# A rounding constant subtracted inside TensorE's transposes, and a centring moved from ScalarE to GpSimd

### What is the reference?

```python
def quant_dequant_act_1x128(x):      # the weight (ctx) has the same with 128x128 blocks
    xb = x.reshape(E, M, K // BLK, BLK)
    amax = jnp.max(jnp.abs(xb), axis=-1, keepdims=True)
    safe = jnp.maximum(amax, ACT_EPS)
    q = (xb * (FP8_MAX / safe)).astype(jnp.float8_e4m3fn)
    return (q.astype(jnp.float32) * (safe / FP8_MAX)).reshape(E, M, K)

xq = quant_dequant_act_1x128(_layernorm(x))
wq = quant_dequant_weight_128x128(ctx)
x = x + jnp.tanh(g_xattn[0]) * jnp.einsum('emk,enk->emn', xq, wq)
```

### What was edited?

The context is rounded in three VectorE instructions in place of four: `less_c` holds minus the constant, in bf16, `val_c` becomes value plus constant, and the transposes are two matmuls by an identity that accumulate in PSUM, one of `val_c` (f32), one of `less_c` (bf16). ScalarE evicts f32 columns where it evicted bf16 ones. For batches one to three the mean is subtracted from x by GpSimd, with a tensor_tensor add whose second operand is a broadcast column; ScalarE keeps batch zero.

```diff
--- before.py
+++ after.py
@@ -147,7 +147,7 @@
     w = sb(st, "w", [P, INNER * KB], F32)
     ternaries = [w[:, c * INNER:c * INNER + INNER // 2].bitcast(F16) for c in range(KB)]
     val_c = early.mstg[:, 0:TPB * D].rearrange("p (t d) -> p t d", d=D)
-    round_c = early.kv[:].rearrange("p h c -> p (h c)").bitcast(BF16).rearrange("p (t d) -> p t d", d=D)
+    less_c = early.kv[:].rearrange("p h c -> p (h c)").bitcast(BF16).rearrange("p (t d) -> p t d", d=D)
     val_x = [keep[:].rearrange("p t c -> p (t c)").bitcast(F32).rearrange("p (t d) -> p t d", d=D), sb(st, "val_x1", [P, TPB, D], F32)]
     magic = spare[:].rearrange("p (t d) -> p t d", d=D)
     ctxT, xT = ([sb(st, name, [P, KB, S], F32)[:], t[:].rearrange("p h k s -> p (h k s)").bitcast(F32).rearrange("p (k s) -> p k s", s=S)]
@@ -180,7 +180,6 @@
     pst = ps(st, "pst", [P, D], F32)
     pw0 = ps(st, "pw0", [P, D], F32)
     tp = [pair[:, n * S:(n + 1) * S] for pair in (pair0, pair1) for n in range(2)]
-    tpb = [t.bitcast(BF16)[:, 0:S] for t in tp]
     p_sum = pw0[:, 0:1]
 
     QUARTET = 4
@@ -346,13 +345,24 @@
                     v = val_x[b % 2][:, t, :].rearrange("p (k i) -> p k i", i=P)
                     nc.gpsimd.tensor_tensor(v, v, spread(dq_x[b % 2][:, t * KB:(t + 1) * KB], P), ALU.mult).then_inc(s_deq, 1)
 
+            def centre(b):
+
+                pool.wait_ge(s_veps, b + 1)
+                need(pool, s_turn, 2 * KB * (b - 1))
+                for t in range(TPB):
+                    ins = nc.gpsimd.tensor_tensor(val_x[b % 2][:, t, :], x[:, b * TPB + t, :], neg_mean[:, t:t + 1].broadcast_to([P, D]), ALU.add)
+                ins.then_inc(s_centred, 1)
+
             ln_power(0)
             ln_power(1)
+            centre(1)
             weight_scale(0)
             whole_values(0)
             ln_power(2)
+            centre(2)
             whole_values(1)
             ln_power(3)
+            centre(3)
 
             chain = Chain(pool, b_pool)
 
@@ -437,7 +447,6 @@
             def centre(b):
 
                 act.wait_ge(s_veps, b + 1)
-                need(act, s_turn, 2 * KB * (b - 1))
                 for t in range(TPB):
                     ins = nc.scalar.activation(val_x[b % 2][:, t, :], x[:, b * TPB + t, :], ACT.Identity, bias=neg_mean[:, t:t + 1])
                 ins.then_inc(s_centred, 1)
@@ -454,6 +463,7 @@
 
             def scale_x(b):
                 act.wait_ge(s_scale, 2 * b + 2)
+                act.wait_ge(s_centred, b + 1)
                 v = val_x[b % 2]
                 for t in range(TPB):
                     for k in range(KB):
@@ -468,7 +478,7 @@
                     act.wait_ge(s_turn, n + 1)
                     for t in range(TPB):
                         q, seg = slice(t * P, (t + 1) * P), t * KB + k
-                        ins = nc.scalar.mul(ctxT[b % 2][:, k, q], tpb[n % TURNS][:, q], dq_ctx[b % 2][:, seg:seg + 1])
+                        ins = nc.scalar.mul(ctxT[b % 2][:, k, q], tp[n % TURNS][:, q], dq_ctx[b % 2][:, seg:seg + 1])
                     ins.then_inc(s_evac, 1)
 
             def columns_x(b, t0=0, t1=TPB):
@@ -496,7 +506,6 @@
 
             columns_ctx(0)
             mean(0)
-            centre(1)
             scale_ctx(1)
             columns_x(0)
             scale_x(1)
@@ -504,7 +513,6 @@
 
             columns_ctx(1)
             ternary(0, 1)
-            centre(2)
             scale_ctx(2)
             ternary(0, 2)
             columns_x(1)
@@ -512,7 +520,6 @@
             ternary(0, 3)
 
             columns_ctx(2)
-            centre(3)
             scale_ctx(3)
             abs_sum(1)
             columns_x(2)
@@ -568,7 +575,9 @@
                     n = 2 * KB * b + k
                     need(pe, s_evac, n - TURNS + 1)
                     for t in range(TPB):
-                        mm = nc.tensor.transpose(tpb[n % TURNS][:, t * P:(t + 1) * P], round_c[:, t, k * P:(k + 1) * P], identb[:])
+                        q, columns = slice(k * P, (k + 1) * P), tp[n % TURNS][:, t * P:(t + 1) * P]
+                        nc.tensor.matmul(columns, val_c[:, t, q], ident[:], start=True, stop=False)
+                        mm = nc.tensor.matmul(columns, less_c[:, t, q], identb[:], start=False, stop=True)
                     mm.then_inc(s_turn, 1)
 
             def turn_x(b, t0=0, t1=TPB):
@@ -729,11 +738,14 @@
                                         of_token, ALU.mult).then_inc(s_scale, 1)
 
             def quantise_ctx(b):
+
                 dve.wait_ge(s_scaled, 2 * b + 1)
                 need(dve, s_quant, 2 * b)
                 need(dve, s_turn, 2 * KB * (b - 1) + KB)
-                round_e4m3(val_c.rearrange("p t (k i) -> p (t k) i", i=P), msegs,
-                           round_c[:].rearrange("p t (k i) -> p (t k) i", i=P)).then_inc(s_quant, 1)
+                v, m, n = (t.rearrange("p t (k i) -> p (t k) i", i=P) for t in (val_c, magic, less_c))
+                link(nc.vector.tensor_scalar(m.bitcast(U32), v.bitcast(U32), 0x7F800000, None, ALU.bitwise_and))
+                link(nc.vector.tensor_scalar(n, m, 2.0 ** -6, -1.5 * 2.0 ** 20, ALU.max, ALU.mult))
+                nc.vector.tensor_tensor(v, v, n, ALU.subtract).then_inc(s_quant, 1)
 
             def quantise_x(b, halves=None):
                 dve.wait_ge(s_scaled, 2 * b + 2)
```

### What does the profiler show before the change?

How to read it: one execution, slowest core, us unless ns; L and a number is a source line. 1 busy time by engine, 2 the same in 40 slices (tenths; PEclk the granted TensorE clock), 3 DMA queues, 4 the chain that set the end, 5 groups by cost and what they waited for, 6 DMA issues and landing times. The chain is left out here.

```text
span 1050.7 us, 16731 instructions
## 1 busy us (share of the span) xinstructions
PE 925.3 (88%) x5123; PEld 411.4 (39%) x5124; DVE 696.9 (66%) x1384; ACT 553.1 (53%) x848; POOL 519.2 (49%) x550
## 2 busy tenths in 40 slices
PE   0476889998799899999998998999899999999758
PEld 0333444443333233333322233534355555565313
DVE  6989979997896866777678747874324544332157
ACT  5999979897377677666576725343211111111110
POOL 1212547753245756765666711047278879400730
PEclk9987899999999999999999998999999999999969
DMA  8997446666354334323212429978579988565953
GB/s 324 349 246 198 108 95 106 115 121 120 105 137 97 87 105 101 78 63 89 61 47 78 67 87 211 335 243 275 177 159 223 229 203 197 136 127 167 355 160 120
DMA packets 254672, 165.57 MB, mean 158 GB/s; under 512 B 192596, under 2 KB 221268, under 8 KB 253832
## 3 DMA queue, kind: packets, MB, share of 16 engines
q1 hardware_dynamic: 245656, 135.64, 50.8%
q0 software_dynamic: 8080, 27.60, 8.1%
q10 hardware_dynamic: 864, 1.44, 0.4%
HBM read 74.47 MB, written 45.47 MB: 114 GB/s over the span
## 5 line engine op out<-in xcount | busy, mean ns | idle before, releaser
L1840 DVE CUSTOM_DVE_ANT_0 ajunk<-p_row,mask_row 128x512 bf16<-128x512 f32 x256 | 166.2, 685 | 64.8 <-PE p_row L1664 57.2
L1575 ACT ACTIVATE prob<-p_pair,mask_col,any_key 128x512 f32<-128x512 f32 x168 | 122.0, 774 | 65.6 <-PE p_pair L1719 65.2
L1664 PE MATMUL p_row<-ks,early_place 99*128 99x512 f16 x256 | 98.1, 385 | 15.0 <-DVE top L1840 14.2
L1719 PE MATMUL p_pair<-early_place,ks 101*128 101x512 f16 x256 | 97.2, 384 | 6.1 <-ACT prob L1575 4.8
L3055 DVE SCALAR_TENSOR_TENSOR shid<-p_pair,ssilu 128x352 f32<-128x352 f32 x36 | 18.9, 525 | 95.8 <-PE p_pair L2945 95.8
L1575 ACT ACTIVATE early_place<-p_pair,mask_col,any_key 128x512 f32<-128x512 f32 x88 | 64.0, 775 | 28.4 <-PE p_pair L1719 28.3
L2960 PE MATMUL s_down<-mw,shT 128*128 (+5 forms) x396 | 75.8, 379 | 1.0 <-DMA shT<-shidr 1.0
L2874 ACT ACTIVATE ssilu<-s_gate 128x352 f32<-128x352 f32 x36 | 16.7, 465 | 108.1 <-PE s_gate L2945 108.1
L2862 POOL DMA_INDIRECT mw<-y_slots,dest x32 | 30.6, 957 | 73.1 <-DMA y_slots<-spare 63.7
L613 PE MATMUL po<-w2T,ctxT 128*128 128x512 f16 x256 | 57.7, 379 | 3.6 <-DMA ctxT<-w 3.6
L1416 POOL TENSOR_TENSOR o<-raw_o,rec 128x512 f32<-128x512 f32 x15 | 20.1, 1341 | 78.6 <-DMA rec<-inv_d 78.6
(11 more groups left out here) (447 smaller groups left out, 2195.1 us busy)
## 6 DMA issues: line engine op xcount, KB each, us to landing
x_slots<-nought SPq DMA_DIRECT2D x6, 1536.0 KB, 13.6
y_slots<-spare SPq DMA_DIRECT2D x36, 256.0 KB, 2.5
early_place<-in_ctx SPq DMA_DIRECT2D x8, 1024.0 KB, 5.4
early_place<-halves_d SPq DMA_DIRECT2D x45, 128.0 KB, 2.5
halves_d<-halves SPq DMA_DIRECT2D x18, 256.0 KB, 2.0
x<-in_x SPq DMA_DIRECT2D x4, 1024.0 KB, 7.9
w<-in_L_ffn_w SPq DMA_DIRECT2D x1, 4096.0 KB
w<-in_L_ffn_w SPq DMA_DIRECT2D x4, 1024.0 KB
```

The source lines that it names most:

```text
L1575: nc.scalar.activation(prob_of(KB * blk + k, pr)[:, c, :], p_col[c][:], ACT.Exp, bias=mask_col[:, b, k:k + 1], scale=any_key[:, b:b + 1]). ...
L1664: nc.tensor.matmul(p_row[n % 2][:], qs[0:ROWS_R, j, g, t * P:(t + 1) * P], ks[b % 2][0:ROWS_R, g, :], start=True, stop=True).then_inc(t_ro ...
L1719: nc.tensor.matmul(p_col[c][:], ks[b % 2][0:ROWS_C, g, k * P:(k + 1) * P], qs[0:ROWS_C, j, g, :], start=True, stop=True).then_inc(t_col, 1)
L1840: nc.vector.tensor_tensor_reduce(junk[:, n % 2, :], p_row[n % 2][:], mask_row[:, blk // HPG, :], 1.0, -3e38, ALU.add, ALU.max, top[blk % 2 ...
```

### How long did it take before?

| | before |
|---|---|
| median of three runs | 1060.24 us (1059.17 to 1061.88) |
| the profiled execution: its time, its span | 1052.42 us, 1050.7 us |
| busy PE / DVE / ACT / POOL | 925.3 / 696.9 / 553.1 / 519.2 us |
| mean granted TensorE clock | 0.968 |

### What was predicted before the run?

VectorE was taken to bound the kernel from about 30 to 125 us. Terms: -9.2 (VectorE), +6 (GpSimd's centrings), +1 (TensorE's turns), about -0.5 (ScalarE) give -2.7 us, so 1057.5 us, between 1051 and 1063.

### Did it help?

Change in run time: +0.87%.

The changed kernel takes 1069.15 us (median of seven, 1064.67 to 1072.46) against 1059.17 us (median of seven). The ratio is 1.0087, with a 95% interval of 1.0057 to 1.0118: slower by 6.0 to 12.5 us. The forecast was 1057.5 us, between 1051 and 1063. Two later comparisons, on two chips, gave 1.0102 (1.0065 to 1.0138) and 1.0036 (1.0007 to 1.0065): the sign is firm, and the three estimates of the size run from 3.8 to 10.8 us.

A forecast was written before the change was run, and what follows sets the result against it.

The forecast's parts named there:

- VectorE bounds the kernel: From about 30 to 125 us VectorE is the bound; dropping L682 (2.29 us) in four batches takes 9.2 us off it.
- TensorE's turn grows by about 2 us a batch: Turning the context by f32 and bf16 matmuls: about 2 us more a batch, mostly hidden behind the eviction; 1 us charged.
- GpSimd's centrings cost 2 to 2.5 us in each of three batches: Batches one to three: each GpSimd centring, 4.2 us, slows VectorE's instructions beside it; 6 us lost in all.
- ScalarE's relief: ScalarE loses three centrings, 7.8 us in all; about 0.5 us gained where that does end a wait.
- The way to the other side: VectorE's perf-mode instructions stand still through each centring (12.6 us), turns cost 1 us: +4.4 us; chance of slower 0.15.

### Why was the forecast wrong?

The main cause of the slowdown is the longer way in which TensorE turns the context. Sixteen transposes in bf16 took 0.9 us at full clock; sixteen pairs of an f32 matmul and a bf16 matmul take 5.3 us. With the old transposes put back in the changed kernel (of the constants alone, so that the rounded context is left out) it went from 1.0102 to 1.0033 of before on the same chip, 7.3 us; with the long turns alone, VectorE's four instructions kept, the kernel was at 1.0085 (1.0055 to 1.0115).

GpSimd's centrings are the smaller part. With the centrings alone the kernel was at 1.0015 (0.9977 to 1.0053); the change without them was at 1.0004 where the change beside it was at 1.0036, 3.4 us, with intervals that overlap.

The ternary products are TensorE's work of the second stage. By the start of the last one of its second layer (260.3 us before), the parts of the change can be followed from one trace to another:

- VectorE's saving alone: 1.1 us sooner (260.3 to 259.2).
- TensorE's long turns on top of it: 4.3 us later (to 263.5).
- GpSimd's centrings on top: 2.3 us later (to 265.8). That is the 5.5 us of the first trace; two more traces have 6.5 and 6.9.

The steps of the forecast:

**"VectorE bounds the kernel, so its four instructions of 2.29 us are 9.2 us."** This failed, and was the largest miss: with this saving alone the first ternary product came 1.9 us sooner, and the kernel was at 1.0013 of before. VectorE's busy time of 88 to 98% hid that two chains ran side by side. One is VectorE's own list. The other goes from the rounded x over GpSimd's scaling (4.0 us), TensorE's turn (4 us) and two products (7 us) to the residual that VectorE adds before it starts on the next batch. Before, the last product that VectorE needed in a batch ended 0.6 us after VectorE could have used it in the first batch, and 0.9 and 0.3 us ahead of its use in the next two: the second chain was as long as the first. VectorE waited 3.1 us for TensorE up to the first ternary product (2.5 for maxima, 0.6 for products). With VectorE's saving alone it waited 12.1 us (4.7 and 7.4), so 9.0 of the 9.2 us went into waits. In batch zero the saving had no effect at all, since TensorE has the sum of the weights ahead of the turned maxima in its list and that sum waits for a ScalarE pass ending at 31.6 us.

**"TensorE's turn grows by about 2 us a batch, up to 4 at a low clock, hides behind the eviction, and costs 1 us in all."** The second miss. The f32 matmul was priced from the f32 transposes of x, 0.13 us each (eight in 1.04 us). As a matmul that accumulates it leaves two records and comes 0.28 us before its successor (118.72 to 119.00), 0.33 with the bf16 one. A turn grew by 4.4 us at full clock, and by 6.3 us in batch zero (8.2 us, from 24.8 to 33.0, against 1.9). There one piece followed another after 0.64 us (25.51 to 26.15), and after 0.33 later, and the old bf16 turn too took 1.9 us there against 0.9. A factor of two is what the lower of the clock's two levels would give. The profile reads a granted clock of 1.00 in this stretch, but the first clock record in this trace begins at about 30.5 us, about when the pieces become short, so that reading says nothing of the time before. The eviction does hide it from ScalarE, but not from TensorE's own list: the last two products of the batch before and the turn of x stand behind it, and they are the second chain. For the last turn of the context, VectorE ended its rounding only 0.4 us later than before (115.0 against 114.6), and the turn of x behind it came 8.1 us later. The Trainium skill, in "TensorE: Matmul & The Clock Gate", under Terms, says of the transpose mode that it is four times faster for FP32. The traces agree in direction and give about two (0.28 against 0.13 us a piece of 128x128).

**"GpSimd's centrings cost 2 to 2.5 us in each of three batches, 6 us."** (Three times 2 to 2.5 is 6 to 7.5; the sum took the lower end.) The mechanism was right. With the centrings alone one VectorE group in the first batch was held up by 2.29 us (2.07, 1.95 and 3.01 us in place of 1.22, 1.23 and 2.29), while the centring itself stretched from 4.02 to 6.00 us. That agrees with the Trainium skill, "SBUF — State Buffer", under Who interferes with whom: the two engines share a port pair, which goes to whoever issues first for the whole instruction where VectorE is in a two-port mode, and a VectorE instruction with two SBUF inputs contends with a GpSimd instruction that reads SBUF as well. The size was too large: 4.8 us at VectorE's last scale, 3.0 us at the first ternary product, and 2.3 within the change. There the first centring falls into a wait of VectorE for TensorE and costs it 0.5 us, the second 1.6 (two VectorE instructions of 0.17 and 1.22 us took 0.92 and 2.06) and the third 0.8. The forecast did not have GpSimd's own list: in the third batch its scaling of x, which TensorE's turn of x needs, started 1.3 us after VectorE had ended its rounding, and 0.1 us after it before and without the centrings. Running later, this scaling also fell beside two small instructions of VectorE, which took 0.84 and 0.96 us in place of 0.60 and 0.18.

**"ScalarE's relief gives 0.5 us."** No gain shows. In the changed kernel ScalarE waits 5.1 us for VectorE's `q_ctx` at 92 to 97 us, where it waited 1.9 before.

The way to the other side was named as a full standstill of VectorE beside GpSimd, 1064.6 us. The first comparison (1069.15 us) was past that, and for another reason: the saving that was not there, and TensorE's list.

What stays open: the first stage accounts for 5.5 to 6.9 us, and the three comparisons give 3.8 to 10.8. The remainder runs from about -3 to +4 us. It comes from behind the ternary products, where the kernels have the same code but for one wait written in another way. That part took 790.4 us in the trace of before and 792.5 to 805.2 us in the nine others, so that one execution cannot place a few us. There the granted clock falls near 290 us (10 us at 0.83 before, 10 us each at 0.65 and 0.50 after) and again near 1010 us (to 0.50 in both), at times that differ between executions. That this clock makes the remainder was not tested. The change without GpSimd's centrings began its last ternary product 3.2 us late in two traces, yet was at 0.9970 and 1.0004 of before (2.1 and 1.1 us slower by the medians); and with the same turns but without VectorE's saving the kernel was at 1.0085, though its last ternary product came only 1.0 us later than that. The shares of the parts in the whole time are thus less certain than those in the first stage.

### What carries over to other kernels?

An engine that is busy for 95% of a stage is not yet its bound: for each thing that it takes from another engine, compare when that was ready with when it was used, and follow it back round the batch. If another chain returns to the same engine only a microsecond ahead of its use, that is all that a saving on the engine can buy there. Work moved to an engine with idle time must be placed in its list: what it delays is whatever stands behind it there. And price an f32 matmul from a matmul, not from a transpose of the same shape.

### What did the runs show of the hardware?

- A piece of 128x128 in f32 took TensorE 0.13 us as a transpose and 0.28 us as a matmul by the identity, at full clock; a bf16 matmul after it added 0.06 us (118.66 to 118.72), so here summing a second operand in PSUM cost little and the f32 operand was what cost.
- Four GpSimd tensor_tensor instructions of 128x512 took 4.02 us beside a VectorE that mostly waited and 6.00 us beside one at work, which lost 2.29 us in turn; a VectorE tensor_tensor, not only its tensor_scalar, was held up (3.01 against 2.29 us).
